# One fused loop over pairs of batches: order of the attention statistics, the attention input's transposes and the second batch's output

## The chip, the cores and the metric

One core of one Trainium2 chip runs the kernel. The metric is the device time of one execution in microseconds (us). TensorE is called PE, VectorE DVE, ScalarE ACT, GpSimd POOL and SyncE SP, as in the profile. Line numbers (L576) are those of the kernel before.

## The reference, cut to what matters

Sixteen batches of 512 nodes with 128 features, float32, go through four graph layers, each of which has a layer norm and a ReLU ahead of it and adds its result to the running `x`:

```python
h = relu(layernorm(x)); x = x + L0(h, adj)   # 8 Euler steps: h + dt*f
h = relu(layernorm(x)); x = x + L1(h, adj)   # attention masked by adj
h = relu(layernorm(x)); x = x + L2(h, adj)   # graph convolution, two batch norms
h = relu(layernorm(x)); x = x + L3(h, adj)   # two convolutions, four short LSTMs
```

L1, the attention, is `h = x W + b_lin`, scores `h h^T` times `adj`, where a score of zero becomes -1e16, a softmax over rows, and `softmax @ h + b`. L0's eight steps are linear in the state, so the kernel computes them as a polynomial: powers of one node matrix applied to the input, products with nine feature matrices, summed.

The change lies in the first loop, which does L0 and L1. L2 and L3 come behind it and are left as they are.

## The kernel before

**Layout.** `X` holds the running `x` of all batches in SBUF for the whole kernel. Batches go in pairs (eight pairs). Each product in float32 is done as three matmuls of a high and a low part (`split_matmul`, L42 to L44): ACT rounds a PSUM bank to the high part, and DVE subtracts it from the bank to make the low part. A bank is free again when DVE has done that (counters `a_drained` for L0's three banks, `b_drained` for the attention's four, `o_drained` for the bank of the attention's output). So most steps are a round trip PE, ACT, DVE, PE.

**The loop.** The second block of `phase_a` runs nine turns. In turn i, L0 works on pair i and the attention on pair j = i - 1, and their pieces are written out by hand in turns of a few matmuls each, so that PE has the one's work while ACT and DVE do the other's. Each engine has its own program of the turn (four functions, all named `turn`), and executes it in order; semaphores tie them. Turn 0 has no attention, turn 8 (called final) no L0, and does the preparation of L2 in its place: `adj_transposes`, `degrees`, `weight_transposes` and so on. PE's turns 1 to 7 are one hardware loop.

**Order on PE in a turn** (pair i for L0, j for the attention): `x0_transposes(i)` (8 transposes), `m_powers(i, 0)` and `m_powers(i, 1)` (24 matmuls each: the powers 1 and 2 of the node matrix for the pair's first and second batch), `in_transposes(j)` (8 transposes of the normalised attention input), `project(j)` (6 matmuls), `g_term(i, 2)`, `h_transposes(j)`, and so on up to `attend(j, 1)` (12 matmuls, the second batch's attention times values) and `out_transposes(j, 1)` (4 transposes of its output). Transposes carry line 576 for all of them.

**What PE's first pieces wait for.** The second half of `m_powers(i, 0)` goes to the bank that the first `x0` transposes filled, so it waits for DVE's `power_rest(i, 0)` (L862). The second half of `m_powers(i, 1)` waits for `power_rest(i, 2)` (L865), which waits for ACT's `power_round(i, 2)`. `in_transposes(j)` waits for ACT's `normalise` of the attention (L177), which waits for POOL's `scales` (L169 and L171: a power and a product on 8 columns), which waits for DVE's `statistics` (L154 to L163). `project(j)` waits for DVE's `c_rest(j, 0)` and `(j, 1)` (L894), each behind ACT's rounding of the transposed input (L733). `out_transposes(j, 1)` waits for DVE's `attention(j, 1)` (the copy of L933), and behind it DVE's `attention_rows(j, 1)` (L942) adds the output to `X`.

**Order on DVE at the start of a turn**: `ln1.statistics(j)` for the attention's norm, `power_rest` 0 and 1, `ln2.statistics(j - 1)`, `power_rest` 2, `ln0.statistics(i + 1)`, `power_rest` 3, `c_rest` 0 and 1, `power_rest` 4 and 5. At the end: `rest_of_probs(j, 1)`, `residual(i)` (L887, which adds L0's result to `X`), `attention(j, 1)`, `attention_rows(j, 1)`.

**Order on ACT**: `power_round` 0 and 1, `ln1.normalise(j)` (8 activations), `power_round` 2 and 3, the rounding of the transposed input, `power_round` 4 and 5, `project(j)`. **On POOL**: `ln1.scales`, `ln2.scales`, `add_b` (the bias of the attention added to `X`, L832), `ln0.scales`. SP issues no transfer inside the turns; the loop's block has only small transfers of L2's parameters, at its start.

`keep_warm` (L50) is PE work without use: matmuls of the identity with itself, 24 calls in the final turn.

Of the kernel before, what the change touches and what calls it, by code (L numbers as in the profile page):

```python
# [19 lines left out]
PAIR = 2  # L20
# [26 lines left out]
def keep_warm(pe, bank, ident, count):  # L47

    for _ in range(count):
        pe.matmul(bank[:, 0:P], ident[:, :], ident[:, :], start=True, stop=True)  # L50
# [142 lines left out]
def phase_a(nc, sb, sb_split, sem, passed, bank_a, bank_b, X, ident, pow_half, m_t, scratch, rows_sum, ln2, layer2,  # L193
# [7 lines left out]
    with ctx:  # L201
# [330 lines left out]
        with nc.Block() as block:  # L532
# [11 lines left out]
            def _(pe):  # L544
# [70 lines left out]
                def in_transposes(j):  # L615
                    pe.wait_ge(ln1.has_rows, j + 1)
                    for b in range(PAIR):
                        transpose_tiles(c_slot(j, b), [rows[:, k, b, :] for k in range(KT)]).then_inc(b_filled, 1)
# [33 lines left out]
                def out_transposes(j, b):  # L652
                    pe.wait_ge(b_drained, C * j + OUT[b] + C_BANKS + 1)
                    pe.wait_ge(o_drained, PAIR * j + b + 1)
                    transpose_tiles(bank_out, [out_t[:, k * P:(k + 1) * P] for k in range(KT)]).then_inc(o_filled, 1)

                def turn(i, zero, one):
                    j = i - 1
                    final = not zero
                    if zero:  # L660
                        x0_transposes(i)
                        m_powers(i, 0)
                    if final:
                        pe.wait_ge(a_drained, A * i + A_BANKS)
                        adj_transposes(range(0, A_BANKS))
                        pe.wait_ge(o_drained, PAIR * j + 1)
                        keep_warm(pe, bank_out, ident, 24)
                    if zero:
                        m_powers(i, 1)
                    if one:  # L670
                        in_transposes(j)
                    if final:
                        adj_transposes(range(A_BANKS, KT))
                    if one:
                        project(j)
                    if zero:
                        g_term(i, 2)
                    if one:
                        h_transposes(j)
                    if zero:  # L680
                        g_transposes(i, 2)
                    if one:
                        score(j, 0)
                    if zero:
                        g_term(i, 1)
                    if one:
                        probs_transposes(j, 0)
                    if zero:
                        g_transposes(i, 1)
                    if one:  # L690
                        score(j, 1)
                    if final:
                        weight_transposes()
                        dinv_by_column()
                    if one:
                        attend(j, 0)
                    if final:
                        adj_transposes(range(SCALED, SCALED + 2))
                    if zero:
                        g_term(i, 0)  # L700
                    if one:
                        out_transposes(j, 0)
                        probs_transposes(j, 1)
                    if final:
                        adj_transposes(range(SCALED + 2, SCALED + KT))
                    if zero:
                        g_transposes(i, 0)
                    if one:
                        attend(j, 1)
                        out_transposes(j, 1)  # L710

                turn(0, True, False)
                with pe.Fori(1, PAIRS) as i:
                    turn(i, True, True)
                turn(PAIRS, False, True)

            @block.scalar
            def _(act):
# [107 lines left out]
            @block.gpsimd  # L826
            def _(pool):
                def add_b(j):
                    pool.wait_ge(ln1.has_rows, j + 1)
                    for b in range(PAIR):  # L830
                        xs = X[:, :, bass.ds(PAIR * j + b, 1), :].rearrange("p k a d -> p k (a d)")
                        last = pool.tensor_tensor(xs, xs, b_row[:, :].unsqueeze(1).to_broadcast([P, KT, D]), ALU.add)  # L832
                    last.then_inc(has_xb, 1)

                def turn(i, one, two, ahead, final=False):
                    if one:
                        ln1.scales(pool, pow_half, i - 1)
                    if two:
                        ln2.scales(pool, pow_half, i - 2)
                    if one:  # L840
                        add_b(i - 1)
                    if final:
                        pool.wait_ge(has_deg, 1)
                        pool.tensor_tensor(dinv[:, :], deg[:, :], pow_half[:, 0:KT], ALU.pow).then_inc(has_dinv, 1)
                    if ahead:
                        ln0.scales(pool, pow_half, i + 1)

                turn(0, False, False, True)
                turn(1, True, False, True)
                with pool.Fori(2, PAIRS - 1) as i:  # L850
                    turn(i, True, True, True)
                turn(PAIRS - 1, True, True, False)
                turn(PAIRS, True, True, False, True)

            @block.vector
            def _(dve):
# [140 lines left out]
                def turn(i, zero, one, ahead, two):  # L997
                    j = i - 1
                    final = not zero
                    if one:  # L1000
                        dve.wait_ge(a_drained, A * i + A_BANKS)
                        ln1.statistics(dve, X, j, j)
                    if final:
                        adj_rest(range(0, A_BANKS))
                    if zero:
                        for f in range(2):
                            power_rest(i, f)
                    if two:
                        dve.wait_ge(o_drained, PAIR * j + 1)
                        ln2.statistics(dve, X, j - 1, j - 1)  # L1010
                    if zero:
                        power_rest(i, 2)
                    if ahead:
                        ln0.statistics(dve, X, i + 1, i + 1)
                    if zero:
                        power_rest(i, 3)
                    if one:
                        for b in range(PAIR):
                            c_rest(j, b, b, hn_t.hi[:, b, :], hn_t.lo[:, b, :], relu=True)
                    if zero:  # L1020
                        for f in (4, 5):
                            power_rest(i, f)
# [40 lines left out]
                        rest_of_probs(j, 1)  # L1063
                    if zero:
                        residual(i)
                    if final:
                        scaled(range(2, KT))
                    if one:
                        attention(j, 1)
                        attention_rows(j, 1)  # L1070

                for _ in range(A_BANKS):
# [978 lines left out]
```

## Time and profile before

| What | us |
|---|---|
| Median of 3 runs | 1152.77 (1152.21 to 1153.19) |
| Profiled execution | 1155.55 |
| Its span, first to last instruction | 1153.6 |
| PE busy in it | 1049.9 (91%) |
| DVE busy | 842.3 (73%) |
| ACT busy | 592.4 (51%) |
| POOL busy | 84.7 (7%) |

Rows of the timeline give the start in us from the span's first instruction, the us from the first start to the last end of a run of equal instructions (x4: four of them), the engine, the line, the operation, its output and inputs, and in brackets the idle time of the engine before it and what ended it. The ends of matmuls are modelled: a 128x512 matmul is shown with 0.39 us though the next one starts after 0.23, so stalls of PE are read from start to start. `Y` is the scratch area: rows, scores, probabilities and output all lie in it. `ah_t` and `m` in the trace are the powers of the node matrix, `x_t` their transposed products.

### The profile page before, as it was taken

To read this page: it belongs to the slowest core of one execution; us is meant where nothing else is said; L and a number is where in the kernel's file an instruction comes from. 1 tells how busy PE (TensorE), PEld (TensorE's weight loads), DVE (VectorE), ACT (ScalarE), POOL (GpSimd) and SP (SyncE) were. 2 spreads that over 40 slices of the span, in tenths; PEclk is the share of its full clock that TensorE was granted. 3 is DMA by queue.
4 is the path that set the end of the run, shared out by engine and by line. 5 is a ranking of instruction groups with operands and counts; after the bars stand their busy time and mean duration, and the time that the engine had idled before them with its cause. 6 is when DMAs were issued, how large, how long until landed. Compare 5 with 4: busy or idle time off the path is not lost. (4 is left out here: it accounts for less than half of the span.)

```text
span 1153.6 us, 16500 instructions
## 1 busy us (share of the span) xinstructions
PE 1049.9 (91%) x5405; PEld 873.3 (76%) x5405; DVE 842.3 (73%) x2098; ACT 592.4 (51%) x1158; POOL 84.7 (7%) x98
## 2 busy tenths in 40 slices
PE   5899999999999999996799888989998998999896
PEld 5777878777877777785688536868987996898685
DVE  6745767677776776767988677568877887686877
ACT  2333535253525344433445674576677668563854
POOL 0002020201102020202000001100010010000000
PEclk9999999999999999998799998999999999999988
DMA  7000000000000000000020100000010010001001
GB/s 192 10 1 1 1 0 0 0 0 0 0 0 0 0 0 0 1 0 1 1 64 0 11 0 1 1 0 1 1 38 1 1 38 1 1 1 37 1 1 37
DMA packets 27556, 12.74 MB, mean 11 GB/s; under 512 B 7152, under 2 KB 26480, under 8 KB 27504
## 3 DMA queue, kind: packets, MB, share of 16 engines
q1 hardware_dynamic: 27504, 12.09, 4.1%
q8 instruction: 28, 0.46, 0.2%
q14 instruction: 24, 0.20, 0.1%
HBM read 7.89 MB, written 4.19 MB: 10 GB/s over the span
## 5 line engine op out<-in xcount | busy, mean ns | idle before, releaser
L872 DVE TENSOR_TENSOR Y<-bank_a,Y 128x512 f32<-128x512 f32 x48 | 33.1, 689 | 87.9 <-PE bank_a L44 87.9
L1593 ACT ACTIVATE Y<-bank_a,gate_bias 128x512 f32<-128x512 f32 (+2 forms) x156 | 76.2, 566 | 34.2 <-PE bank_a L1730 33.9
L745 ACT ACTIVATE Y<-Y,neg_max 128x512 f32<-128x512 f32 x64 | 46.1, 721 | 79.2 <-DVE neg_max L913 77.1
L1593 ACT ACTIVATE Y<-bank_b,gate_bias 128x512 f32<-128x512 f32 (+2 forms) x156 | 76.0, 566 | 13.5 <-PE bank_b L1730 12.9
L1599 ACT ACTIVATE Y<-s_c 128x512 f32<-128x512 f32 (+2 forms) x88 | 45.5, 517 | 61.7 <-DVE s_c L1864 44.9
L169 POOL TENSOR_TENSOR ln_rstd<-ln_var,pow_half 128x8 f32<-128x8 f32 (+1 forms) x24 | 39.4, 1642 | 505.2 <-DVE ln_var L163 505.2
L177 ACT ACTIVATE Y<-X,ln_shift,ln_rstd 128x128 f32 (+1 forms) x128 | 51.0, 481 | 34.9 <-POOL ln_shift L171 34.9
L576 PE MATMUL bank_b<-ident,Y 128*128 128x128 f32 x320 | 48.0, 288 | 15.4 <-DVE Y L933 8.3
L576 PE MATMUL bank_a<-ident,Y 128*128 128x128 f32 x384 | 54.5, 278 | 5.6 <-ACT Y L177 2.5
L42 PE MATMUL bank_a<-x_t_hi,R_hi 128*128 128x512 f32 x144 | 57.1, 397 | 0.0
L44 PE MATMUL bank_a<-x_t_hi,R_lo 128*128 128x512 f32 x144 | 57.0, 396 | 0.0
L43 PE MATMUL bank_a<-x_t_lo,R_hi 128*128 128x512 f32 x144 | 56.9, 395 | 0.0
L733 ACT ACTIVATE probs_t_hi<-bank_b 128x512 fp32r<-128x512 f32 x48 | 27.1, 599 | 56.8 <-PE bank_b L576 56.8
L576 PEld LDWEIGHTS bank_b<-ident,Y 128*128 128x128 f32 x320 | 39.4, 148 | 21.8 <-DVE Y L933 11.9
L576 PEld LDWEIGHTS bank_a<-ident,Y 128*128 128x128 f32 x384 | 45.1, 143 | 10.4 <-issue 2.7
L721 ACT ACTIVATE x_t_hi<-bank_a 128x512 fp32r<-128x512 f32 x48 | 26.2, 595 | 51.0 <-PE bank_a L576 42.3
L42 PE MATMUL bank_a<-at_hi,g_rows_hi 128*128 128x512 f32 x128 | 50.9, 398 | 0.0
L44 PE MATMUL bank_a<-at_hi,g_rows_lo 128*128 128x512 f32 x128 | 50.7, 396 | 0.0
L43 PE MATMUL bank_a<-at_lo,g_rows_hi 128*128 128x512 f32 x128 | 50.6, 395 | 0.0
L1884 DVE TENSOR_TENSOR Y<-Y 128x258 f32<-128x258 f32 (+3 forms) x88 | 48.3, 549 | 3.0
L1882 DVE TENSOR_TENSOR s_h_hi<-Y 128x512 fp32r<-128x512 f32 (+2 forms) x64 | 35.1, 548 | 19.7 <-ACT Y L1599 17.7
L913 DVE CUSTOM_DVE_ANT_0 Y<-Y 128x512 f32<-128x512 f32 x64 | 42.6, 684 | 0.0
(420 smaller groups left out, 3241.4 us busy)
## 6 DMA issues: line engine op xcount, KB each, us to landing
X<-in_x_dram SPq DMA_DIRECT2D x16, 256.0 KB, 4.0
out_dram<-X SPq DMA_DIRECT2D x16, 256.0 KB, 2.6
adj_rows<-in_adj_dram SPq DMA_DIRECT2D x1, 1024.0 KB, 6.0
Y<-in_L_gnn_Whh_dram SPq DMA_DIRECT2D x1, 768.0 KB, 8.1
w_raw<-in_L_gnn_W_dram SPq DMA_DIRECT2D x2, 128.0 KB, 2.2
wg_raw<-in_L_gnn_Wg_dram SPq DMA_DIRECT2D x2, 64.0 KB, 2.1
bg_raw<-in_L_gnn_bg_dram SPq DMA_DIRECT2D x2, 64.0 KB, 2.8
w_raw<-in_L_gnn_w_dram SPq DMA_DIRECT2D x1, 64.0 KB, 5.2
```

What stands on the lines that cost most here:

```text
L42: pe.matmul(out, w.hi, x.hi, start=start, stop=False, skip_group_check=shared)
L43: pe.matmul(out, w.hi, x.lo, start=False, stop=False, skip_group_check=shared)
L44: return pe.matmul(out, w.lo, x.hi, start=False, stop=stop, skip_group_check=shared)
L169: pool.tensor_tensor(rstd, self.var[:, :], pow_half[:, :], ALU.pow).then_inc(self.has_rstd, 1)
L177: last = act.activation(self.rows[:, k, b, :], self.tile(X, pair, k, b), ACT.Identity, bias=self.of_tile(self.shift, n, t), scale=self.of_ ...
L576: last = pe.transpose(bank[:, k * P:(k + 1) * P], tile, ident[:, :])
L745: act.activation(probs[:, nt, :], scores[:, nt, :], ACT.Exp, bias=neg_max[:, b, nt:nt + 1], scale=-1.0, accum_out=row_sum[:, b, nt:nt + 1] ...
L913: dve.tensor_tensor_reduce(scores[:, nt, :], scores[:, nt, :], probs[:, nt, :], -1.0, 3.0e38, ALU.add, ALU.min, neg_max[:, b, nt:nt + 1]). ...
L1593: act.activation(dst, src, ACT.Tanh if g == CELL else ACT.Sigmoid, bias=gate_bias[:, p - 1, g:g + 1]).then_inc(s.gates_read, 1)
L1599: act.activation(dst, src, ACT.Tanh).then_inc(s.has_tc, 1)
L1882: dve.tensor_tensor(hi, tc_w, o_w, ALU.mult).then_inc(s.h_hi, 1)
L1884: dve.tensor_tensor(tc, tc, o, ALU.mult).then_inc(s.has_h, 1)
```

## The change

The three moves of the title, with what goes with them: on DVE, `ln1.statistics` of pair i is done at the end of turn i, behind `residual(i)` and ahead of the copy `attention(j, 1)`, where it was the first step of turn i + 1; `attention_rows` of the second batch is done in the next turn, behind `ln0.statistics`; `ln2.statistics` goes behind `c_rest`. On PE, `out_transposes` of the second batch stands in the next turn between `m_powers(i, 0)` and `in_transposes(j)`, and `in_transposes(j)` ahead of `m_powers(i, 1)`. On POOL, `ln0.scales` and `add_b` go ahead of `ln2.scales`. In the final turn `keep_warm` stands behind the input's transposes with 8 calls in place of 24. PE's turn 1 is written out and the hardware loop begins at turn 2. ACT's program is the same.

```diff
--- before.py
+++ after.py
@@ -654,7 +654,7 @@
                     pe.wait_ge(o_drained, PAIR * j + b + 1)
                     transpose_tiles(bank_out, [out_t[:, k * P:(k + 1) * P] for k in range(KT)]).then_inc(o_filled, 1)
 
-                def turn(i, zero, one):
+                def turn(i, zero, one, two):
                     j = i - 1
                     final = not zero
                     if zero:
@@ -663,12 +663,15 @@
                     if final:
                         pe.wait_ge(a_drained, A * i + A_BANKS)
                         adj_transposes(range(0, A_BANKS))
+                    if two:
+                        out_transposes(j - 1, 1)
+                    if one:
+                        in_transposes(j)
+                    if zero:
+                        m_powers(i, 1)
+                    if final:
                         pe.wait_ge(o_drained, PAIR * j + 1)
-                        keep_warm(pe, bank_out, ident, 24)
-                    if zero:
-                        m_powers(i, 1)
-                    if one:
-                        in_transposes(j)
+                        keep_warm(pe, bank_out, ident, 8)
                     if final:
                         adj_transposes(range(A_BANKS, KT))
                     if one:
@@ -707,12 +710,14 @@
                         g_transposes(i, 0)
                     if one:
                         attend(j, 1)
+                    if final:
                         out_transposes(j, 1)
 
-                turn(0, True, False)
-                with pe.Fori(1, PAIRS) as i:
-                    turn(i, True, True)
-                turn(PAIRS, False, True)
+                turn(0, True, False, False)
+                turn(1, True, True, False)
+                with pe.Fori(2, PAIRS) as i:
+                    turn(i, True, True, True)
+                turn(PAIRS, False, True, True)
 
             @block.scalar
             def _(act):
@@ -835,15 +840,15 @@
                 def turn(i, one, two, ahead, final=False):
                     if one:
                         ln1.scales(pool, pow_half, i - 1)
+                    if ahead:
+                        ln0.scales(pool, pow_half, i + 1)
+                    if one:
+                        add_b(i - 1)
                     if two:
                         ln2.scales(pool, pow_half, i - 2)
-                    if one:
-                        add_b(i - 1)
                     if final:
                         pool.wait_ge(has_deg, 1)
                         pool.tensor_tensor(dinv[:, :], deg[:, :], pow_half[:, 0:KT], ALU.pow).then_inc(has_dinv, 1)
-                    if ahead:
-                        ln0.scales(pool, pow_half, i + 1)
 
                 turn(0, False, False, True)
                 turn(1, True, False, True)
@@ -997,26 +1002,24 @@
                 def turn(i, zero, one, ahead, two):
                     j = i - 1
                     final = not zero
-                    if one:
-                        dve.wait_ge(a_drained, A * i + A_BANKS)
-                        ln1.statistics(dve, X, j, j)
                     if final:
                         adj_rest(range(0, A_BANKS))
                     if zero:
                         for f in range(2):
                             power_rest(i, f)
+                    if ahead:
+                        ln0.statistics(dve, X, i + 1, i + 1)
+                    if two:
+                        attention_rows(j - 1, 1)
+                    if zero:
+                        power_rest(i, 2)
+                        power_rest(i, 3)
+                    if one:
+                        for b in range(PAIR):
+                            c_rest(j, b, b, hn_t.hi[:, b, :], hn_t.lo[:, b, :], relu=True)
                     if two:
                         dve.wait_ge(o_drained, PAIR * j + 1)
                         ln2.statistics(dve, X, j - 1, j - 1)
-                    if zero:
-                        power_rest(i, 2)
-                    if ahead:
-                        ln0.statistics(dve, X, i + 1, i + 1)
-                    if zero:
-                        power_rest(i, 3)
-                    if one:
-                        for b in range(PAIR):
-                            c_rest(j, b, b, hn_t.hi[:, b, :], hn_t.lo[:, b, :], relu=True)
                     if zero:
                         for f in (4, 5):
                             power_rest(i, f)
@@ -1063,10 +1066,13 @@
                         rest_of_probs(j, 1)
                     if zero:
                         residual(i)
+                        dve.wait_ge(a_drained, A * (i + 1) + A_BANKS)
+                        ln1.statistics(dve, X, i, i)
                     if final:
                         scaled(range(2, KT))
                     if one:
                         attention(j, 1)
+                    if final:
                         attention_rows(j, 1)
 
                 for _ in range(A_BANKS):
```

## Rows read from the trace of the kernel before

**Rows 1.** the page's first part: busy us, share of the span, instructions

```profile
PE 1049.9 (91%) x5405; PEld 873.3 (76%) x5405; DVE 842.3 (73%) x2098; ACT 592.4 (51%) x1158; POOL 84.7 (7%) x98
```

**Rows 2.** two turns: busy us (instructions) of PE, PEld, DVE, ACT, POOL, then PEclk, DMA

```profile
154.77:216.00 61.23, 58.53 (x292) 47.40 (x293) 44.57 (x131) 27.25 (x59) 8.02 (x8) 1.00 0.00 0
...
460.80:522.00 61.20, 58.43 (x292) 47.36 (x293) 41.14 (x112) 23.22 (x50) 6.19 (x6) 1.00 0.00 0
```

**Rows 3.** waits of PE in turns 2 to 7: total us, times, longest

```profile
PE bank_b L42 <- DVE hn_t_lo L894: 5.9, 6, 1.0
```

**Rows 4.** timeline of PE, end of turn 1 and start of turn 2

```profile
153.60 0.39 PE L44 MATMUL bank_b<-probs_t_hi,hn_t_lo 128*128 128x512 f32 x1
154.77 0.66 PE L576 MATMUL bank_b<-ident,Y 128*128 128x128 f32 x4 [0.78 <-DVE Y L933]
155.36 1.09 PE L576 MATMUL bank_a<-ident,Y 128*128 128x128 f32 x8
156.20 0.48 PE L42 MATMUL bank_a<-m_hi,x_hi 128*128 128x512 f32 x1
...
158.85 0.40 PE L44 MATMUL bank_a<-m_hi,x_lo 128*128 128x512 f32 x1
159.93 0.50 PE L42 MATMUL bank_a<-ah_t_hi,x_hi 128*128 128x512 f32 x1 [0.68 <-DVE x_t_lo L862]
...
165.40 0.39 PE L44 MATMUL bank_a<-m_hi,x_lo 128*128 128x512 f32 x1
165.95 0.50 PE L42 MATMUL bank_a<-ah_t_hi,x_hi 128*128 128x512 f32 x1 [0.15 <-DVE x_t_lo L865]
...
169.29 0.60 PE L576 MATMUL bank_b<-ident,Y 128*128 128x128 f32 x4
170.87 0.50 PE L42 MATMUL bank_b<-hn_t_hi,w_l_hi 128*128 128x512 f32 x1 [0.98 <-DVE hn_t_lo L894]
```

**Rows 5.** timeline of DVE over the same stretch

```profile
152.31 1.28 DVE L887 TENSOR_TENSOR X<-bank_a,X 128x512 f32<-128x512 f32 x2
154.03 0.69 DVE L933 COPY Y<-bank_b 128x512 f32<-128x512 f32 x1 [0.44 <-PE bank_b L44]
155.54 1.12 DVE L942 SCALAR_TENSOR_TENSOR X<-bank_b,inv_sum,X 128x128 f32<-128x128 f32 x4 [0.83 <-PE bank_b L576]
156.59 1.63 DVE L154 BATCH_NORM_STATS2 ln_stats<-X 128x6 f32 x8
158.37 0.64 DVE L159 BATCH_NORM_AGGREGATE ln_mv<-ln_stats 128x2 f32<-128x6 f32 x8
...
159.12 0.16 DVE L163 TENSOR_SCALAR ln_var<-ln_mv 128x8 f32<-128x8 f32 x1
159.19 1.28 DVE L862 SCALAR_TENSOR_TENSOR x_t_lo<-bank_a,x_t_hi 128x512 fp32r<-128x512 f32 x2
```

**Rows 6.** timeline of POOL over the same stretch

```profile
159.37 1.64 POOL L169 TENSOR_TENSOR ln_rstd<-ln_var,pow_half 128x8 f32<-128x8 f32 x1 [50.08 <-DVE ln_var L163]
```

**Rows 7.** timeline of ACT over the same stretch

```profile
161.49 3.20 ACT L177 ACTIVATE Y<-X,ln_shift,ln_rstd 128x128 f32 x8 [4.36 <-POOL ln_shift L171]
```

**Rows 8.** timeline of PE at the start of turn 1

```profile
101.34 0.40 PE L44 MATMUL bank_a<-ah_t_hi,x_lo 128*128 128x512 f32 x1
...
109.64 0.50 PE L42 MATMUL bank_b<-hn_t_hi,w_l_hi 128*128 128x512 f32 x1 [0.97 <-DVE hn_t_lo L894]
```

**Rows 9.** timeline of ACT at the start of turn 1

```profile
100.22 3.23 ACT L177 ACTIVATE Y<-X,ln_shift,ln_rstd 128x128 f32 x8 [4.43 <-POOL ln_shift L171]
```

**Rows 10.** timeline of PE in the final turn

```profile
523.95 5.62 PE L50 MATMUL bank_b<-ident 128*128 128x128 f32 x48
532.05 0.66 PE L576 MATMUL bank_a<-ident,Y 128*128 128x128 f32 x4 [2.48 <-ACT Y L177]
...
535.73 0.77 PE L42 MATMUL bank_b<-hn_t_hi,w_l_hi 128*128 128x512 f32 x1 [1.99 <-DVE hn_t_lo L894]
```

**Rows 11.** a stretch of the final turn, columns as in rows 2

```profile
535.00:540.00 5.00, 4.26 (x13) 3.19 (x14) 1.96 (x4) 2.95 (x6) 2.42 (x2) 0.50 0.00 0
```

More of the change, by code:

```diff
@@ L665, in turn @@
                         adj_transposes(range(0, A_BANKS))
-                        pe.wait_ge(o_drained, PAIR * j + 1)
-                        keep_warm(pe, bank_out, ident, 24)
+                    if two:
+                        out_transposes(j - 1, 1)
+                    if one:
+                        in_transposes(j)
                     if zero:
                         m_powers(i, 1)
-                    if one:
-                        in_transposes(j)
+                    if final:
+                        pe.wait_ge(o_drained, PAIR * j + 1)
+                        keep_warm(pe, bank_out, ident, 8)
                     if final:
@@ L1007, in turn @@
                             power_rest(i, f)
+                    if ahead:
+                        ln0.statistics(dve, X, i + 1, i + 1)
                     if two:
-                        dve.wait_ge(o_drained, PAIR * j + 1)
-                        ln2.statistics(dve, X, j - 1, j - 1)
+                        attention_rows(j - 1, 1)
                     if zero:
                         power_rest(i, 2)
-                    if ahead:
-                        ln0.statistics(dve, X, i + 1, i + 1)
-                    if zero:
                         power_rest(i, 3)
@@ L1019, in turn @@
                             c_rest(j, b, b, hn_t.hi[:, b, :], hn_t.lo[:, b, :], relu=True)
+                    if two:
+                        dve.wait_ge(o_drained, PAIR * j + 1)
+                        ln2.statistics(dve, X, j - 1, j - 1)
                     if zero:
```

## The prediction

> **What bounds the kernel now.** I read the page's busy shares first. PE is busy 91% of the span, DVE 73%, ACT 51%, POOL 7% [rows 1]. So PE sets the pace on the whole, and what an edit in this loop can win is PE's idle time there. The view of stretches is next. Turns 2 to 7 run from 154.77 to 522.00, 61.2 us each, with PE at a granted clock of 1.00 and DVE at work for 41 to 45 us of a turn [rows 2]. So DVE has slack in a turn, but not necessarily at its head. PE's waits over these six turns show that one stall returns every turn at the same size: `project` waits for DVE's L894 six times, 5.9 us in all [rows 3]. Then the timeline of PE shows where in the turn it stalls. I read it from start to start, since the shown ends are modelled. 165.40 minus 159.93 is 5.47 us for 23 steps, the first of them 0.1 longer, so a matmul costs 0.233 us; eight transposes cost 0.84, four 0.42 [rows 4].
>
> Between the last `attend` matmul of a turn (153.60) and `project` of the next (170.87) there are four stalls [rows 4]:
> - before `out_transposes`: 1.17 between starts less 0.23 is 0.94, and the four transposes behind it take 0.59 in place of 0.42: 1.11;
> - at the second half of `m_powers(i, 0)`: 158.85 to 159.93 less 0.23 is 0.85, and 0.1 for the slow first matmul behind a stall: 0.95;
> - at the second half of `m_powers(i, 1)`: 0.55 less 0.23, and 0.1: 0.42;
> - before `project`: 169.29 to 170.87 less 0.42 is 1.16.
>
> Together 3.64 us a turn. The timelines of DVE, POOL and ACT say why. DVE does `residual`, waits for `attend`, copies, waits for the transposes, adds the rows (155.54), and only then starts the statistics (156.59 to 159.28); L862, for which PE stands, comes behind them [rows 5]. POOL's power starts at 159.37 [rows 6], ACT's normalise at 161.49, for 3.20 us [rows 7], and ACT's rounding for L865 stands behind that.
>
> **The change, part by part.**
>
> *Statistics at the end of turn i.* `residual` ends at 152.31 + 1.28 = 153.59 [rows 5]. The statistics wait for its write; the like gap inside the statistics is 158.37 less 158.22, 0.15. So they start at 153.74 and, with the 2.69 us of before (156.59 to 159.28), the variance is there at 156.43. It was at 159.28: 2.85 us earlier. On DVE the copy `attention(j, 1)` is now queued behind: 156.34 to 156.94 (0.60 from start to start), then L862 for the first batch, done at 157.62. Who waits for the copy is `out_transposes`, which now comes much later.
>
> *PE's new order, on the clock of before.* `x0_transposes` start at 153.83 and the powers at 154.67; their first half's last matmul starts at 157.32 (2.65 later, [rows 4]), so PE could go on at 157.55. L862 ends at 157.62, and PE followed it by 0.06 before (159.87 to 159.93): 157.68. Of 0.95 a stall of 0.23 is left. The second half ends at 160.58. `out_transposes` stand there without a wait, 0.42 us, to 161.02; the 1.11 is gone.
>
> *`in_transposes` ahead of `m_powers(i, 1)`.* They need normalise. From variance to ACT's start it was 161.49 less 159.28, 2.21; then 3.20; then 0.06 to PE. So 156.43 + 5.47 = 161.90: PE waits 0.88 us, and 0.17 more for the slow first transposes. This is the **new wait**; 24 matmuls, `project` and all behind stand behind it on PE. They go on at 162.91. The first batch's low part (L862) and the second's are long there.
>
> *What the 24 matmuls now hide.* Behind normalise, ACT's rounding for L865 begins at about 161.8; DVE's L865 is done by about 163.1, PE needs it at 165.7: the 0.42 goes. The transposed input is rounded and split by about 165 (two roundings, two L894 of 0.60 to 0.68); `project` comes at 168.6: the 1.16 goes. If that cover were gone, 1.16 would return. So `project` starts at 162.91 + 0.09 + 24 x 0.233 = 168.59 in place of 170.87, its first matmul 0.1 shorter: **2.38 us a turn**. The same by stalls: 3.64 less 0.23 less 1.05 is 2.36.
>
> *Moves that cost nothing.* DVE's `attention_rows` (1.12 us [rows 5]) waits for `out_transposes` ahead of L865: done at about 162.4, before ACT delivers. `ln0.statistics` (2.69) fit between L862 and that, `ln2.statistics` between L894 (165) and the fifth product's low part (168), which PE needs at about 172. On POOL, `ln1.scales` stays first; `ln0.scales` and `add_b` serve ACT and DVE 20 us and more later. No transfer moves. PE's turn 1 written out is the same instructions; what fetching them costs no row shows, and I bound it between 0 and 0.5 us once.
>
> *Turn 1.* Before it there is no attention output, so the statistics already stood where they now stand. Only the new wait comes: PE is at `in_transposes` at 101.57 [rows 8], normalise ends at 103.45 [rows 9], so PE waits 1.94 there, and `project` comes at 103.51 + 1.01 + 5.68 = 110.20 in place of 109.64: a **loss of 0.46** with the 0.1.
>
> *Final turn.* `in_transposes` can start 8.30 us behind the last `attend` matmul (161.90 less 153.60). That matmul is 1.17 ahead of 522.00, so at 529.13 in place of 532.05 [rows 10]. From there to `project` it was 3.68; now 8 `keep_warm` calls stand between, a third of 5.62, 1.87. At full clock `project` starts at 534.68, a gain of 1.05. But PE now has almost nothing from 523.95, where `keep_warm` began [rows 10], to 529.1. After the idle time of before, PE's granted clock was 0.50, its lower level of 1.2 GHz [rows 11]. If that comes earlier now, transposes and `keep_warm` take about 3.3 us longer, and `project`, which ran at that level before, some 1.2 less. Bounds: 2.2 lost to 2.2 gained. I take **zero**: the longer idle makes the low clock likely there, and the two then nearly cancel.
>
> **Sum.** 6 x 2.37 - 0.46 + 0 = 13.8 us. The profiled execution took 1155.55 with a span of 1153.6; 2.78 above the median of 1152.77. Taken from the median: **1139.0 us**.
>
> Bounds of the forecast: the gap between `residual` and statistics 0 to 0.3, a loop turnaround on PE now between `attend` and the `x0` transposes, 0 to 0.2 (no row shows it by itself): 1.9 to 2.7 a turn. With turn 1 (0 to -0.9) and the final turn (2.2 either way) that is 8.3 to 18.4 us: 1134 to 1144.5.
>
> **A rule weighed.** POOL's power now runs beside the copy of L933, which it did not before. The copy takes 0.69 us [rows 5], as a two-operand subtraction from a bank does (two L862 in 1.28), so nothing shows it in a faster mode, and POOL began 0.09 us after the variance with L862 running [rows 6]. The Trainium skill ("SBUF — State Buffer", section "Who interferes with whom") says that a DVE copy can enter a mode with two ports, and then holds the port pair that it shares with GpSimd until it ends. No run here shows that for a copy out of a bank.
>
> **Rivals.**
> 1. *POOL waits for the copy.* If L933 held POOL back, the power would start 0.60 later, and so `in_transposes`: 1.77 a turn, 1142.6. That is the result by the rule above. The 0.09 us beside L862 speaks against it [rows 5, 6]. Chance 0.05, within the forecast's bounds.
> 2. *Slower: POOL waits until DVE pauses.* The new wait grows past the stalls that it replaced. The point is 2.37 us: normalise done at 164.3, not 161.9. One way: the power held off through DVE's whole run of copy, two L862 and `ln0.statistics`, to 160.8 instead of 156.5; 4.3 later, 1.9 lost a turn: 1152.8 + 11.6 + 0.5 = 1165. Against it: POOL's power took 1.64 us beside the same kind of work [rows 5, 6]. Chance 0.07.
> 3. *Less: DVE comes late to the statistics, or the final turn gives back.* If DVE's backlog puts `residual` 1.2 us later against PE, each turn wins 1.2, and with 2.2 lost at the end it is 1148. For it: `residual` ended only 0.44 before the copy could start. Chance 0.12.
> 4. *More: the new wait is not there*, because the chain to normalise overlaps better: 3.4 a turn, 20 in all, 1132.7. Against it: each link waits for the one before. Chance 0.08.
> 5. *Nothing*: the head's gain is lost again at the turn's end, where PE would wait for DVE. It does not, having 17 us of slack a turn [rows 2]: 1152.8. Chance 0.04.
>
> The forecast has 0.69 (0.64 without rival 1 inside it). About 0.2% (2.3 us) can be told from no change. Rivals 1, 3, 4 and the forecast are faster: 0.89, less a little for what I did not see, 0.88; same 0.05; slower 0.07. The range takes rivals 3 and 4 in nearly whole: 1132 to 1147.
>
> **What would show it.** Right: turns of 58.8 us; in PE's waits L933 and L894 gone, in their place one wait on ACT's L177 of about 0.9 a turn and 1.9 in turn 1; L865 gone; L862 about 0.1. POOL's power within 0.1 of the variance. Wrong: a wait at `project` that stays, an L177 wait over 2 us, turns of 60 us or more, or waits of PE at the turn's end that were not there before.

## The result and the profile after

| What | before | changed |
|---|---|---|
| Median | 1152.98 us (4 runs, 1152.21 to 1154.73) | 1141.08 us (4 runs, 1139.06 to 1141.99) |
| Ratio, 95% interval | | 0.9892 [0.9873, 0.9911] |
| Profiled execution | 1155.55 us | 1140.23 us |
| Its span | 1153.6 us | 1138.4 us |

The change made the kernel 1.1% faster: 11.9 us between the medians, 15.3 between the profiled executions. Forecast were 13.8 us and 1139.0.

The page's first part of the changed kernel (to [rows 1]). The same work is done in less time; the 32 PE instructions fewer are the 16 `keep_warm` calls, two records each:

```profile
PE 1042.1 (92%) x5373; PEld 869.7 (76%) x5373; DVE 841.9 (74%) x2098; ACT 592.7 (52%) x1158; POOL 84.8 (7%) x98
```

Turns 2 and 7 of the changed kernel, from the first `x0` transpose to that of the next turn (us, then busy us of PE, PEld, DVE, ACT, POOL, granted clock, DMA); they answer to [rows 2], where a turn took 61.2:

```profile
153.53:212.30 58.77, 57.84 (x294) 47.53 (x292) 44.49 (x132) 27.35 (x59) 8.06 (x8) 1.00 0.00 1
447.57:506.25 58.68, 57.85 (x293) 47.52 (x292) 41.03 (x113) 23.31 (x50) 6.24 (x6) 1.00 0.00 0
```

PE's waits from 100 us, inside the head of turn 1, to the end of turn 7 (total, times, longest; the other views of PE's waits below begin there too):

```profile
PE bank_a L576 <- ACT Y L177: 5.9, 7, 1.8
PE bank_a L42 <- DVE x_t_lo L867: 1.1, 5, 0.4
```

The wait on L894 of [rows 3] is gone, that on the copy too. What is left is the wait of `in_transposes` on ACT's normalise (L177; 1.8 of its 5.9 us are turn 1's) and a small one on L867, the L862 of before: 0.41 in turn 3, 0.17 in each of turns 4 to 7. (Ahead of 100 us, turn 1 has one more wait for it, 0.53 us, which was 0.58 before.)

The timeline of PE at the head of turns 2 and 3 shows them in their places. It answers to [rows 4]:

```profile
153.53 1.03 PE L576 MATMUL bank_a<-ident,Y 128*128 128x128 f32 x8
...
160.29 0.60 PE L576 MATMUL bank_b<-ident,Y 128*128 128x128 f32 x4
161.70 0.65 PE L576 MATMUL bank_a<-ident,Y 128*128 128x128 f32 x4 [0.81 <-ACT Y L177]
...
162.54 0.48 PE L42 MATMUL bank_a<-m_hi,x_hi 128*128 128x512 f32 x1
...
168.23 0.40 PE L42 MATMUL bank_b<-hn_t_hi,w_l_hi 128*128 128x512 f32 x1
```

The same over the head of turn 3:

```profile
212.30 1.03 PE L576 MATMUL bank_a<-ident,Y 128*128 128x128 f32 x8
...
216.53 0.50 PE L42 MATMUL bank_a<-ah_t_hi,x_hi 128*128 128x512 f32 x1 [0.41 <-DVE x_t_lo L867]
...
219.43 0.60 PE L576 MATMUL bank_b<-ident,Y 128*128 128x128 f32 x4
220.52 0.65 PE L576 MATMUL bank_a<-ident,Y 128*128 128x128 f32 x4 [0.49 <-ACT Y L177]
...
227.05 0.40 PE L42 MATMUL bank_b<-hn_t_hi,w_l_hi 128*128 128x512 f32 x1
```

From the last `attend` matmul (0.23 ahead of the `x0` transposes) to `project` it is 14.93 us in turn 2 and 14.99 in turn 3; it was 17.27. Ahead of `project` nothing is waited for.

DVE's timeline over the head of turn 3 answers to [rows 5]: `residual`, statistics, copy, then the splits.

```profile
210.83 1.27 DVE L892 TENSOR_TENSOR X<-bank_a,X 128x512 f32 x2
212.26 1.65 DVE L154 BATCH_NORM_STATS2 ln_stats<-X 128x6 f32 x8 [0.15 <-DVE X L892]
...
214.82 0.16 DVE L163 TENSOR_SCALAR ln_var<-ln_mv 128x8 f32<-128x8 f32 x1
215.19 0.69 DVE L938 COPY Y<-bank_b 128x512 f32<-128x512 f32 x1 [0.21 <-issue]
215.80 1.28 DVE L867 SCALAR_TENSOR_TENSOR x_t_lo<-bank_a,x_t_hi 128x512 fp32r<-128x512 f32 x2
```

POOL's timeline there (to [rows 6]); the power begins at once:

```profile
215.06 1.64 POOL L169 TENSOR_TENSOR ln_rstd<-ln_var,pow_half 128x8 f32<-128x8 f32 x1 [45.55 <-DVE ln_var L163]
```

ACT's timeline there (to [rows 7]); normalise starts 2.37 us behind the variance's start, as it did before (161.49 less 159.12):

```profile
217.19 3.19 ACT L177 ACTIVATE Y<-X,ln_shift,ln_rstd 128x128 f32 x8 [3.17 <-POOL ln_shift L171]
```

The final turn in PE's timeline (to [rows 10]):

```profile
509.69 0.66 PE L576 MATMUL bank_b<-ident,Y 128*128 128x128 f32 x4 [1.97 <-DVE Y L938]
514.32 1.11 PE L576 MATMUL bank_a<-ident,Y 128*128 128x128 f32 x4 [3.97 <-ACT Y L177]
...
516.08 2.43 PE L50 MATMUL bank_b<-ident 128*128 128x128 f32 x16
...
520.94 0.47 PE L42 MATMUL bank_b<-hn_t_hi,w_l_hi 128*128 128x512 f32 x1 [1.99 <-DVE hn_t_lo L899]
```

ACT's timeline ahead of `project` there:

```profile
518.98 0.60 ACT L760 ACTIVATE at_hi<-bank_a 128x512 fp32r<-128x512 f32 x1 [4.72 <-PE bank_a L576]
519.48 0.59 ACT L738 ACTIVATE hn_t_hi<-bank_a 128x512 fp32r<-128x512 f32 x1
```

The idle 1.99 us ahead of `project` do not mean that `keep_warm` costs nothing. ACT rounds the bank of the `adj_transposes` that stand there (L760) before the transposed input (L738), and these transposes stand behind `keep_warm` on PE. So `keep_warm` delays `project` in full; the 1.99 us were there before too [rows 10].

The clock in that turn, stretches with columns as above (to [rows 11]); PE has little to do before `in_transposes`, and the clock is lower there, not at `project`:

```profile
510.00:515.00 5.00, 1.03 (x7) 0.79 (x5) 4.26 (x10) 3.19 (x8) 1.62 (x3) 0.53 0.00 0
515.00:520.00 5.00, 3.95 (x27) 3.71 (x25) 0.00 (x0) 1.02 (x3) 1.84 (x2) 0.79 0.00 0
```

Where the time went between the two profiled executions. The last `attend` matmul of a turn is taken as the bound of turns, and the next block's first `keep_warm` as the end of the loop:

| Stretch | before, us | changed, us | difference |
|---|---|---|---|
| up to turn 1's transposes | 93.60 | 93.02 | -0.6 |
| rest of turn 1 | 60.00 | 60.28 | +0.3 |
| turns 2 to 7 | 367.23 | 352.72 | -14.5 |
| final turn | 56.54 | 55.53 | -1.0 |
| behind the loop | 576.18 | 576.85 | +0.7 |

The first and the last row are code that is the same in both.

### The profile page after: what moved, and what is told of

Read it like the earlier page. It is cut to its first block and busy times, and to the rows that moved or that the text cites. A ratio compares the mean times of both kernels' runs of the same rounds, so it can differ in the third digit from the quotient of the medians.

```text
span 1138.4 us, 16410 instructions
## 1 busy us (share of the span) xinstructions
PE 1042.1 (92%) x5373; PEld 869.7 (76%) x5373; DVE 841.9 (74%) x2098; ACT 592.7 (52%) x1158; POOL 84.8 (7%) x98
## 5 line engine op out<-in xcount | busy, mean ns | idle before, releaser
L177 ACT ACTIVATE Y<-X,ln_shift,ln_rstd 128x128 f32 (+1 forms) x128 | 51.0, 481 | 25.9 <-POOL ln_shift L171 25.9
L738 ACT ACTIVATE probs_t_hi<-bank_b 128x512 fp32r<-128x512 f32 x48 | 27.0, 599 | 56.8 <-PE bank_b L576 56.8
```

Of the source, the lines that this page charges most:

```text
L177: last = act.activation(self.rows[:, k, b, :], self.tile(X, pair, k, b), ACT.Identity, bias=self.of_tile(self.shift, n, t), scale=self.of_ ...
```

## The experiments

The first kernels were made to tell two theories apart. **Theory A**: the two round trips through DVE (copy and statistics) taken out of PE's way make the gain; after it PE's head of a turn is paced by the serial chain `residual`, statistics, POOL, normalise, `in_transposes`, and the new place of `in_transposes` by itself only trades stalls. **Theory B**: putting `in_transposes` between the powers pays.

**The changed kernel again.**

> The changed kernel once more, for its spread beside the four kernels below. First loop: turns 2 to 7 take 58.8 us each by both theories; the time is 1139 to 1142 us. If the gain of 15 us between the two profiled executions and of 12 between the medians differ only because executions differ outside the loop, the turns are the same here to 0.1 us whatever the total is.

Measured: 1140.32 us (1139.08 to 1143.46) against 1155.65 of the kernel before, run beside it, ratio 0.9874 [0.9847, 0.9901]; turns 2 to 7 took 58.80 us each. So the turns agree to 0.02 us on average (58.79 in the other profile). The two gains of 11.9 and 15.3 us between medians differ mostly through the kernel before, 1152.98 in the one set and 1155.65 in the other. Inside the profiled executions two stretches vary that the change does not set: behind the loop 574.0 us here (576.8 in the other), and from the final turn's start to its `project` 16.34 (14.92).

**Input's transposes back behind the powers.**

```diff
+                    if zero:
+                        m_powers(i, 1)
                     if one:
                         in_transposes(j)
-                    if zero:
-                        m_powers(i, 1)
```

> Undoes one move: the attention input's transposes go behind m_powers(i, 1) again. Theory A (the gain comes from the two DVE round trips taken out of PE's way; the place of the input's transposes only trades the stall ahead of project for the wait on normalise): turns of 59.3 us, 0.5 more than the changed kernel, and turn 1 0.3 to 0.5 shorter, 1143 to 1144 us; PE's wait on L177 gone, one wait of about 1.0 a turn on the split of the transposed input back. Theory B (putting the transposes between the powers is what pays): the full 1.16 and more comes back, turns of 60.0 or longer, 1148 us or more.

Measured: 1147.94 us, ratio 0.9926 [0.9901, 0.9951]; turns of 60.05 us. By its numbers that is theory B's. PE's waits, though, name two places:

```profile
PE bank_b L42 <- DVE hn_t_lo L899: 6.9, 7, 1.1
PE bank_a L42 <- DVE x_t_lo L870: 4.1, 7, 0.7
...
```

The wait on L899 (the split of the transposed input) is the one that theory A expects. The one on L870, 0.65 us in each of turns 2 to 7, was not expected by A: with the transposes late, DVE comes late to L899, does the `ln2` statistics behind it, which the change had put there, and so comes late to the split of the second batch's powers. So this run undid a move and kept the order of DVE that fits it.

**The same with `ln2.statistics` ahead of that split.** 

```diff
+                    if two and zero:
+                        dve.wait_ge(o_drained, PAIR * j + 1)
+                        ln2.statistics(dve, X, j - 1, j - 1)
                     if one:
                         for b in range(PAIR):
                             c_rest(j, b, b, hn_t.hi[:, b, :], hn_t.lo[:, b, :], relu=True)
-                    if two:
+                    if two and final:
```

> The run with the attention input's transposes behind m_powers(i, 1) had turns of 60.0 us, with a second wait of 0.65 at g_term on the split of the second batch's powers, because DVE did ln2.statistics ahead of it. Here these statistics go ahead of the split of the transposed input, where DVE stood idle. Theory A (placing the transposes between the powers only trades stalls, and the rest came from DVE's order): that second wait goes, turns of 59.2 to 59.3 us, total 1143 to 1145. Theory B (the place itself pays): turns stay at 59.9 or more, 1147 or more.

Measured: 1144.9 us, ratio 0.9932 [0.9916, 0.9947]; turns of 59.13 us, and the L870 wait gone but for 0.2 us in turn 1, which the run before has too. PE's waits:

```profile
PE bank_b L42 <- DVE hn_t_lo L899: 6.9, 7, 1.1
...
PE bank_a L42 <- DVE x_t_lo L870: 0.2, 1, 0.2
```

The profiled span is 5.3 us shorter than that of the run before (1141.7, 1147.0), as six turns of 0.92 make it. The ratios do not show it: each is against runs of the kernel before that were taken beside it (1153.02 here, 1155.65 there), and their intervals overlap. Against the changed kernel the span is 3.3 longer: 2.0 in the six turns, 1.4 in the final turn (56.72 against 55.30 from its first transposes to the end of the loop; the same code there in both). So A holds for the turns: of the 2.4 us, the place of `in_transposes` is worth 0.34, as long as DVE's order fits the place. Most of B's 1.2 was DVE's order.

**Copy ahead of the statistics on DVE.**

```diff
                     if zero:
                         residual(i)
-                        dve.wait_ge(a_drained, A * (i + 1) + A_BANKS)
-                        ln1.statistics(dve, X, i, i)
                     if final:
                         scaled(range(2, KT))
                     if one:
                         attention(j, 1)
+                    if zero:
+                        dve.wait_ge(a_drained, A * (i + 1) + A_BANKS)
+                        ln1.statistics(dve, X, i, i)
```

> Swaps two steps of DVE at the end of a turn: the copy of the attention's output goes ahead of the statistics, so these start about 0.85 us later. Theory A (PE's head of the turn is paced by the chain residual, statistics, POOL, normalise, transposes): the turn grows by as much, 59.6 us, the wait on L177 from about 0.6 to 1.45, total 1145 to 1146 us. Rival (the chain is not what PE waits for, or has slack): turns stay at 58.8, 1141 us.

Measured: 1147.24 us, ratio 0.9929 [0.9905, 0.9952]; turns of 59.62 us. PE's waits in turns 1 to 7:

```profile
PE bank_a L576 <- ACT Y L177: 8.4, 7, 1.8
PE bank_a L42 <- DVE x_t_lo L867: 3.7, 6, 0.8
```

As theory A has it: the statistics started 154.58 in place of 153.43 against a turn that began 0.24 later, 0.9 us late, and each turn is 0.83 longer. So a delay in the chain from `residual` to normalise goes into the turn almost one to one. The wait on L177 did not grow to the expected 1.45, though: it is 1.1 on average in turns 2 to 7. The other half of the delay shows as a longer wait on L867 (0.6 on average, 0.2 in the changed kernel), since L867 stands behind the late statistics on DVE and comes first on PE.

**Second batch's output back at the end of its turn.**

```diff
-                    if two:
-                        out_transposes(j - 1, 1)
                     if one:
                         in_transposes(j)
...
                         attend(j, 1)
-                    if final:
                         out_transposes(j, 1)
```

> Undoes one move: the second batch's output is transposed at the end of its own turn again, all else as in the changed kernel, so PE waits there for a copy that now stands behind the statistics. Theory A: a stall of about 3 us ahead of it, which takes the place of the wait on L177; turns of 60.7 us, total 1151 to 1153 us, about the kernel before. Rival (putting the output off is a detail, the early statistics carry the gain): turns of 59.5 us or less, 1146 us or less.

Measured: 1167.54 us, ratio 1.0097 [1.0073, 1.0121], slower than the kernel before. The side is A's, the size is not: turns of 61.1 to 63.6 us. PE's timeline where it waits for the copy, at the end of turn 1:

```profile
156.90 1.12 PE L576 MATMUL bank_b<-ident,Y 128*128 128x128 f32 x4 [3.11 <-DVE Y L935]
157.81 1.91 PE L576 MATMUL bank_a<-ident,Y 128*128 128x128 f32 x8
```

The 10 us around the stalls at the ends of turns 1, 2 and 3 (stretches, columns as above):

```profile
154.00:164.00 10.00, 7.10 (x31) 6.28 (x32) 6.69 (x39) 4.76 (x11) 2.06 (x3) 0.83 0.00 1
217.00:227.00 10.00, 7.60 (x41) 6.32 (x42) 7.38 (x38) 4.94 (x12) 3.48 (x3) 1.00 0.00 1
279.00:289.00 10.00, 8.53 (x32) 7.33 (x33) 6.85 (x36) 4.87 (x11) 3.48 (x3) 0.66 0.00 0
```

The wait is the expected 3.1 to 3.5 us. But behind five of the six such waits PE's clock is granted at its lower level for some us (0.66 or 0.83 on average over the 10 us), and the eight `x0` transposes take 1.9 us in place of 1.0 (the x8 row above). The one turn without that, from one start of `out_transposes` (219.40) to the next (280.47), took 61.07, near A's 60.7; the others 62.5 to 63.6. So the early statistics without the later output win nothing: they stand on DVE ahead of the copy that PE waits for, and the one turn at full clock is about as long as one of before (61.07 against 61.2). The loss in the other turns comes with the lower clock.

**`in_transposes` in the middle of the second batch's powers.**

```diff
-                    if one:
-                        in_transposes(j)
                     if zero:
-                        m_powers(i, 1)
+                        m_powers(i, 1, (1,))
+                    if one:
+                        in_transposes(j)
+                    if zero:
+                        m_powers(i, 1, (2,))
```

> One more step in the same direction: the input's transposes go into the middle of m_powers(i, 1), behind its first 12 matmuls, so PE has 2.8 us more work while ACT normalises. Theory A (the only stall of size left at the head of a turn is the wait on normalise, about 0.7 us idle and 0.1 to 0.2 for slow first transposes; 12 matmuls still hide the split of the transposed input): turns of 57.9 us against 58.75, turn 1 shorter by 1.9, total 6 to 7 us under the changed kernel, about 1134. Rival (what is left is hidden work that only moves: with 12 matmuls less behind them, project waits for the split): an L899 wait of 0.7 or more, turns of 58.6 or longer, no gain over 1 us but turn 1.

Measured: 1132.89 us (1132.34 to 1133.66) against 1153.02 of the kernel before, ratio 0.9825 [0.9811, 0.9838]; turns of 57.89 us. The wait on L177 is gone in turns 1 to 7, and no wait on the split of the transposed input came in its place. PE's view of waits has one line:

```profile
PE bank_a L42 <- DVE x_t_lo L869: 1.1, 5, 0.4
```

PE's timeline at the head of turn 3; from the last `attend` matmul to `project` it is 14.28 us (223.76 less 209.48):

```profile
209.71 1.03 PE L576 MATMUL bank_a<-ident,Y 128*128 128x128 f32 x8
...
220.09 0.60 PE L576 MATMUL bank_a<-ident,Y 128*128 128x128 f32 x4
...
223.76 0.39 PE L42 MATMUL bank_b<-hn_t_hi,w_l_hi 128*128 128x512 f32 x1
```

Twelve matmuls behind the transposes hide the split as well as 24 did.

**`keep_warm` ahead of `in_transposes` in the final turn.**

```diff
                     if two:
                         out_transposes(j - 1, 1)
+                    if final:
+                        keep_warm(pe, c_slot(j, 2), ident, 16)
...
-                    if final:
-                        pe.wait_ge(o_drained, PAIR * j + 1)
-                        keep_warm(pe, bank_out, ident, 8)
```

> The final turn alone: its keep_warm calls are put ahead of the input's transposes, 16 of them in a free bank of the attention, in PE's 4 us of waiting for normalise, and none behind. Theory (in the changed kernel's final turn PE stands idle there, its clock falls to 0.5, and transposes and 8 keep_warm calls at that clock stand in the way of project): clock 1.00 over that stretch, project about 3 us earlier after the last attend matmul (11.9 in place of 14.9), total 2 to 3 us less, 1137 to 1138. Rival (the final turn's time is set by DVE's work later): project earlier, but the loop's end not, no change in the total. Turns 1 to 7 as in the changed kernel by both.

Measured: 1139.17 us (1134.54 to 1139.74), ratio 0.9867 [0.9847, 0.9886]: the total is not told apart from the changed kernel's. Inside it, `project` came 12.84 us behind the last `attend` matmul, against 14.92 and 16.34 in the two profiles of the changed kernel, and the loop's end 53.46 us behind it, against 55.53 and 57.25.

The final turn of that kernel in PE's timeline:

```profile
510.59 5.37 PE L50 MATMUL bank_b<-ident 128*128 128x128 f32 x32
...
519.26 0.47 PE L42 MATMUL bank_b<-hn_t_hi,w_l_hi 128*128 128x512 f32 x1 [1.99 <-DVE hn_t_lo L898]
```

Its clock over the same time (stretches, columns as above):

```profile
510.00:515.00 5.00, 4.91 (x29) 4.91 (x30) 4.66 (x11) 3.19 (x8) 1.62 (x3) 0.66 0.00 0
515.00:520.00 5.00, 3.01 (x24) 2.69 (x23) 1.58 (x4) 1.57 (x3) 2.24 (x2) 1.00 0.00 0
```

That is 2.1 of the expected 3 us: the clock was at its lower level at first here too (0.66 over 510 to 515). So the 16 `keep_warm` took 5.4 us instead of 3.7, but in a stretch in which PE waits for the most part anyway. Why the clock was low here stays open. PE had stood still for 1.98 us ahead of `out_transposes`, but it did so for 1.97 us in the last kernel below too, and there the clock was 1.00.

**Both.**

> The two edits of the split transposes and of the earlier keep_warm together. If the gains are at different places and add, 8 to 10 us under the changed kernel, about 1131; if the final turn's gain is given back later, as the split alone.

Measured: 1131.83 us (1128.00 to 1133.87), ratio 0.9815 [0.9794, 0.9836], beside the split alone at 0.9825. The profiled final turn was 2.8 us shorter (53.70 against 56.49), but the totals spread over 6 us: not told apart. The profiles do tell it: in the three kernels with `keep_warm` ahead, the final turn took 53.1 to 53.7 us; in the seven profiles with it behind and the output put off, 55.5 to 58.1. So the loop does end earlier, against the rival above. The code behind the loop, the same in all, varies by more (573.6 to 577.8), which hides it in the totals.

**The copy behind the splits of the `x0` transposes, on the split kernel.** DVE's `attention` of the second batch goes into the next turn:

```diff
                     if zero:
                         for f in range(2):
                             power_rest(i, f)
+                        if two:
+                            attention(j - 1, 1)
...
-                    if one:
+                    if final:
                         attention(j, 1)
```

(In the final turn it stands ahead of `adj_rest`.)

> The kernel with the split transposes, and on DVE the copy of the attention's output put off into the next turn, behind the two splits of the transposed L0 input (L867 of the changed kernel). In the split kernel, PE's only wait left at the heads of turns 3 to 7 is 0.41 us for that split, with a slow first matmul behind it (0.1); the copy of 0.60 and a gap of 0.2 stand ahead of it on DVE. Theory (the stall is DVE's queue: statistics, copy, split): it goes, turns of 57.4 us in place of 57.9, total 2 to 3 us less than the split kernel, about 1130. Rival (the split waits for ACT's rounding, or for the loop's turnaround): the stall stays, turns of 57.9.

Measured: 1132.65 us against 1156.17, ratio 0.9803 [0.9788, 0.9818]; turns of 57.56 us, and PE's view of waits from 100 us to the end of turn 7 is empty. So the wait was DVE's queue. DVE at the head of turn 3:

```profile
211.58 0.16 DVE L163 TENSOR_SCALAR ln_var<-ln_mv 128x8 f32<-128x8 f32 x1
212.06 1.29 DVE L869 SCALAR_TENSOR_TENSOR x_t_lo<-bank_a,x_t_hi 128x512 fp32r<-128x512 f32 x2 [0.32 <-issue]
```

A gap of 0.32 us is still there between the variance and the split, put down to nothing ("issue"). It is 0.27 to 0.32 at the heads of turns 3 to 6, and there is none at those of turns 2 and 7. The head of turn 7:

```profile
442.02 0.16 DVE L163 TENSOR_SCALAR ln_var<-ln_mv 128x8 f32<-128x8 f32 x1
442.14 1.29 DVE L869 SCALAR_TENSOR_TENSOR x_t_lo<-bank_a,x_t_hi 128x512 fp32r<-128x512 f32 x2
```

DVE's program runs turns 2 to 6 as a hardware loop, so the four gaps lie where the loop jumps back. The kernel with the copy ahead of the statistics has them in the same four places (0.26 to 0.31). No kernel without that loop was run, so the loop as their cause is likely but not shown. The 0.33 us a turn are 2 us in all; the ratio's interval overlaps that of the split kernel, so the total shows no gain by itself.

**All three.**

> The same edit on the kernel with split transposes and earlier keep_warm: turns of 57.4, the final turn as in that kernel, 1128 to 1130 us, the fastest of all if the three gains add.

Measured: 1130.69 us (1127.18 to 1132.04) against 1156.17, ratio 0.9775 [0.9756, 0.9794]. Its turns were 57.57 us, its final turn 53.07. Its median is the lowest of all, and its interval lies clear of both of the changed kernel's (0.9892 and 0.9874): 1.0 to 1.2% beyond the change. From the kernel with the split and the later copy, run beside it, it is not told apart (the intervals overlap). The step that the totals show is the split.

Its 16 `keep_warm`, which took 5.4 and 5.0 us in the two kernels above that have them, took 3.74 here at full clock, and `project` came 11.82 us behind the last `attend` matmul, which is what was expected of the first of them (11.9):

```profile
502.13 0.66 PE L576 MATMUL bank_b<-ident,Y 128*128 128x128 f32 x4 [1.97 <-DVE Y L939]
502.62 3.74 PE L50 MATMUL bank_b<-ident 128*128 128x128 f32 x32
```

The clock there (stretch, columns as above):

```profile
500.00:505.00 5.00, 3.03 (x28) 2.87 (x27) 4.76 (x19) 2.39 (x6) 1.84 (x2) 1.00 0.01 2
```

## Why the prediction was right

- **Where PE stalls and what goes.** Three of the four stalls of [rows 4] went and the fourth shrank, as the sum had them. 14.99 us were forecast from the last `attend` matmul to `project`; measured were 14.93 and 14.99. A turn of 2 to 7 won 2.42 us; forecast were 2.37. That it agrees so closely is in part luck, as two terms were off by about as much in opposite directions: `in_transposes` started 8.40 and 8.46 us behind the last `attend` matmul in turns 2 and 3, where 8.30 were forecast, and they took 0.84 us in turn 2 (161.70 to 162.54), without the 0.17 for slow first transposes.
- **The new wait.** 0.88 us were forecast for `in_transposes`. Read from start to start as in the forecast, it is 0.99 in turn 2 (161.70 less 160.29 less 0.42), 0.67 in turn 3 and 0.86 on average over turns 2 to 7; the profile's idle times (0.81 and 0.49) leave out a part, since the shown ends are modelled. The stall for L862 came out larger than the 0.13 forecast: from start to start 0.19 in turn 2, 0.57 in turn 3 and 0.33 in the others. In turn 3 a gap of 0.21 us stands ahead of the copy on DVE, with "issue" as its cause; no row of before had it in that place. It cost nothing, since what PE waits for the split it need not wait for normalise: the chain sets `in_transposes`, as the run with the copy first showed.
- **The cover.** The 24 matmuls hide the split of the transposed input: no wait is left there. Half of them would have done, which the split run shows and the prediction did not ask.
- **Turn 1.** A loss of 0.46 was forecast, 0.28 measured. The two bounds that no row gave were not needed: `x0_transposes` start 0.24 us behind the last `attend` matmul in turn 3, where PE's loop has jumped back, as they do in turn 2, so a turnaround does not show; and what fetching the written-out turn costs, bounded at 0.5, no run shows by itself.
- **The final turn.** Zero was taken for `project`, between 2.2 either way. From the last `attend` matmul it was 14.92 us against 14.90 of before in one execution, and 16.34 in the other. In the first, `in_transposes` started 8.30 us behind that matmul, as forecast, and ran at the lower clock (0.53 over 510 to 515), and `project` ran at full clock: the trade that the forecast named. How much comes at the lower clock varies from one execution to the next: to the loop's end it is 1.0 us shorter than before in the one and 0.7 longer in the other, and the zero lies between.
- **POOL beside the copy.** In turn 3 POOL's power began ahead of the copy (215.06, 215.19), so that turn tells nothing of a wait. In turn 2 the copy was first. DVE's timeline there:

```profile
155.98 0.16 DVE L163 TENSOR_SCALAR ln_var<-ln_mv 128x8 f32<-128x8 f32 x1
156.06 0.68 DVE L938 COPY Y<-bank_b 128x512 f32<-128x512 f32 x1
```

And POOL's:

```profile
156.23 1.65 POOL L169 TENSOR_TENSOR ln_rstd<-ln_var,pow_half 128x8 f32<-128x8 f32 x1 [50.47 <-DVE ln_var L163]
```

POOL began 0.17 us into the copy and 0.09 behind the variance's shown end (156.14), as beside L862 before, and took the usual time. In turns 4 to 7, too, the copy began ahead of the power, which took 1.64 us there. So the copy did not hold POOL back, and rivals 1 and 2 fall. Of the Trainium skill's rule ("SBUF — State Buffer", section "Who interferes with whom") nothing is seen for this copy out of a bank; the same section says that a DVE instruction with at most one SBUF input outside the two-port modes does not contend, and the trace agrees.
- **Rival 3** (1.2 us less a turn) and **rival 4** (no new wait) did not come; a gain of rival 4's size is what the split gets, by another edit. **Rival 5** did not come either: no wait of PE appeared at a turn's end.
- **The total.** 13.8 us lie between the 11.9 and 15.3 of the two sets of medians. The six turns alone won 14.5.

Not tried: a kernel in which only the statistics are early and PE's whole order is the old one (the run with the output put back comes near it), and one in which only the output is put off and the statistics stay at the start of the turn. So how the gain is shared between those two moves is not shown, only that the first without the second wins nothing.

## What to carry to other kernels

When two moves on different engines belong together, cost each without the other: the early statistics alone put 2.7 us ahead of a copy that PE waits for, which takes back what they win, and more where the clock falls behind the wait; only with the consumer of that copy put off was there a gain. To place a step whose input is late, count what the in-order engine can do before it, and how little is needed behind it: a split of the covering work (12 matmuls ahead, 12 behind) took away a wait that the whole block on one side left. Where PE must wait for some us anyway, work without use belongs into that wait, not behind it, where it delays what follows: with `keep_warm` ahead the final turn was 2 to 5 us shorter in the profiles, though the totals do not show it.

## What was not expected of the hardware

- A wait of PE of 3.1 to 3.5 us once a turn, between stretches in which it is busy, was followed by the lower granted clock in five of six turns, and that cost 1.4 to 2.5 us a turn on top of the wait (turns of 62.5 to 63.6 against 61.07).
- At the head of turn 3 a gap of 0.21 us stands behind DVE's variance (0.32 with the copy put later, and there also 0.27 to 0.28 at the heads of turns 4 to 6, where DVE's loop jumps back) that the profile puts down to "issue"; at the head of turn 2 there is none (copy at 156.06, 0.08 ahead of the variance's shown end). No kernel without the loop was run, so what makes it is not shown.
